# An interaction-and-tower kernel: a new order of work on the engines, and a ninth table picked by matmul for half of the batch

## The chip, the core and the metric

The kernel runs on one core of a Trainium2 chip, in one launch. The metric is the device time of the launch in microseconds (us). Five engines work side by side and meet only at semaphores: PE (TensorE, matmuls), DVE (VectorE), ACT (ScalarE), POOL (GpSimd) and SP (SyncE, which here only issues transfers).

## What is computed

A batch of 512 rows. Each row has 128 dense features and 26 indices, one for each of 26 tables of 128-wide vectors (1000, 1250, 12500 or 125000 rows).

```python
e = stack([tbl_f[ids[:, f]] for f in range(26)], axis=1)      # 512 x 26 x 128
sd = einsum('bfd,bd->bf', e, dense)
ss = einsum('bfd,bgd->bfg', e, e)
pairs = ss[:, iu, ju]                                         # f < g: 325 of them
h = concatenate([dense, sd, pairs, dense], axis=1)            # 512 x 607
h = maximum(h @ W_top1 + b_top1, 0)                           # 512 wide
h = maximum(h @ W_top2 + b_top2, 0)                           # 256 wide
y = h @ W_top3                                                # 512 x 1
```

All of it is in float32.

## The kernel before

The batch is cut into four tiles of 128 rows (t = 0 to 3). With the dense features as vector 0 there are 27 vectors a row (v = 0 to 26).

**Two ways to fetch a vector.** Eight small tables (`picks`, line 47) are picked by matmul for all 512 rows at once: the whole table is loaded to SBUF; the ids are spread over 125 partitions by a matmul (`spread`, L606 for DVE's copy, L609 for ACT's); DVE (L399) and ACT (L466, then L470) compare them with row numbers and so make one-hot columns; PE multiplies the table's high part (L635) and its low part (L644) with them. The high part is ACT's rounding of the table (L458); PE passes it through PSUM in chunks of four rows (`pass_high`, L617), and DVE subtracts that from the table to get the low part (L403). A table of 1250 rows has ten one-hots and three chunks, one of 1000 rows eight and two. ACT copies the result into `vecsT` (`place`, L479). The other 18 tables are gathered by POOL, one indirect DMA for each table and tile (L308, 72 in all, tile after tile, group after group).

**Groups.** The 19 vectors that are not picked form six groups (`GROUPS`): four of four, then two vectors, then one. PE transposes a group into one of two PSUM banks (`tp`, L530), even groups to bank 0, odd ones to bank 1; DVE copies bank 0 into `vecsT` and ACT bank 1 (`transposes`, L323 to L330; in tile 0 ACT copies all of them). PE waits for the gathers of the group and for the copy of the bank's last group.

**Per tile.** `products(t)` on PE (L542) makes all dot products of a row's vectors, 128 matmul records a tile, into `gram`. DVE and ACT each take half of them out to `Z` in 16 copies (L341; for tile 3 in 24, the first 8 of them after half of the products). Z of the odd tiles lies in `Wdb`, so it can be written only once `Wda` + `Wdb` has been added (L409, `wd_ready`). Layer 1 is a dense part (`layer1_dense`, L557) and a part on the products (`layer1_pairs`, L565, 32 records); DVE and ACT apply the activation (L377, L442). Layer 2 (L579, 16 records) and layer 3 (L587) follow, and DVE copies `y` (L413).

**Order.** Nothing is scheduled by a tool. Each engine's program is a list written by hand, and an engine does its list strictly in order. PE's list around the change: the pick loop with tile 0's transposes between the tables (`SETUP_GROUPS`), then tile 1's transposes and tile 0's products in turn, and so on, as printed below. `idle` (L517) issues matmuls whose result nobody uses: 12 of them (24 records) stand behind tile 2's first two groups. A wait in these lists is a `wait_ge` on a semaphore; `placed` counts ACT's copies of picked vectors, `gram_copied` the finished Z copies, `tp_copied` the copied groups, `h1_ready` and `h2_ready` the activations.

SP issues the table loads, five of them at once (`TB`), each later one when DVE has made the low part of the table whose buffer it takes; the loads of the layer weights `Wz` (60 DMAs) and `W2s` lie between and behind them on the same queue.

Of the kernel before, what the change touches and what calls it, by code (L numbers as in the profile page):

```python
# [5 lines left out]
ALU = mybir.AluOpType  # L6
ACT = mybir.ActivationFunctionType
# [4 lines left out]
P = 128  # L12
# [3 lines left out]
def dlrm_tower_kernel(nc, dense, ids, tables, W1, b1, W2, b2, W3, out):  # L16
# [30 lines left out]
    picks = [2, 9, 11, 18, 14, 17, 19, 23]  # L47
# [3 lines left out]
    R = max(RS)  # L51
    ON_ACT = [3 if n == 10 else 2 for n in RS]
# [14 lines left out]
    AT = {v: n for n, v in enumerate(gathered_vs[1:])}  # L67
    SLOTS = 3
# [17 lines left out]
    with ExitStack() as ctx:  # L86
# [32 lines left out]

        ids_all = sb("ids_all", [P, NT, F], U32)  # L120
# [36 lines left out]
        ids_spread_act = sem("ids_spread_act")  # L157
        hi_passed = sem("hi_passed")
# [42 lines left out]
        SETUP_GROUPS = [[], [], [0, 1], [2], [3], [4], [5]] + [[]] * (NPK - 7)  # L201

# [87 lines left out]
        def _(pool):  # L290
# [10 lines left out]
            for t in range(NT):  # L301
                for g, vs in enumerate(GROUPS):
# [3 lines left out]
                    for v in vs:  # L306
                        if v:
                            nc.gpsimd.indirect_dma_start(  # L308
                                vecs[:, t % SLOTS, AT[v], :], None, tables[v - 1],
                                bass.IndirectOffsetOnAxis(ids_all[:, t, v - 1:v], 0)).then_inc(gathered[t][g], 16)  # L310

        def copy_out(e, eng, copy, relu):


            def transposes(t, groups):
                for g in groups:
# [8 lines left out]
                    for n, v0, nv in runs(GROUPS[g]):  # L325
# [16 lines left out]


# [31 lines left out]
        def _(dve):  # L375
# [18 lines left out]
            for u in range(NPK):  # L394
# [6 lines left out]
                for n, (r, r1) in enumerate(CHUNKS[u]):  # L401
                    dve.wait_ge(hi_passed, chunks(u) + n + 1)
                    nc.vector.tensor_tensor(tab_lo[:, u % 2, r:r1], table[:, u % TB, r:r1],  # L403
                                            passed[(chunks(u) + n) % 2][:, 0:r1 - r], ALU.subtract).then_inc(lo_ready, 1)
# [3 lines left out]
            dve.wait_ge(wd_loaded, 32)  # L408
            nc.vector.tensor_tensor(Wda[:], Wda[:], Wdb[:], ALU.add).then_inc(wd_ready, 1)  # L409
# [18 lines left out]
            layer2(1)  # L428
            layer3(1)
            transposes(3, [4])  # L430
            layer1(2)
# [8 lines left out]
        def _(act):  # L440
# [19 lines left out]
            def one_hot(u):  # L460
                if u >= 2:
                    act.wait_ge(selected, u - 1)
                act.wait_ge(ids_spread_act, u + 1)
                rs = range(RS[u] - ON_ACT[u], RS[u])
                for r in rs:
                    nc.scalar.activation(onehot[:, u % 2, r, :], wanted_act, ACT.Abs,  # L466
                                         bias=row_neg[RS[u]][0:KP, r:r + 1]).then_inc(apart_ready, 1)
                for n, r in enumerate(rs):
                    act.wait_ge(apart_ready, made(u, True) + n + 1)
                    nc.scalar.activation(onehot[:, u % 2, r, :], onehot[:, u % 2, r, :].bitcast(F32), ACT.Relu,  # L470
                                         bias=1.0, scale=-1.0).then_inc(onehot_act, 1)

            def place(u):
# [3 lines left out]
                step = 1 if u == NPK - 1 else NT  # L477
                for t in range(0, NT, step):
# [4 lines left out]
            for u in range(NPK):  # L483
                one_hot(u)
                if u + 1 < NPK:
                    high_part(u + 1)
# [3 lines left out]
            place(NPK - 1)  # L490
            transposes(0, SETUP_GROUPS[NPK - 1])
# [13 lines left out]
            transposes(3, [3, 5])  # L505
            layer1(2)
            products(3)
# [5 lines left out]
        def _(pe):  # L513
# [6 lines left out]
            def transposes(t, groups):  # L520
                for g in groups:
# [5 lines left out]
                    pe.wait_ge(gathered[t][g], 16 * (len(GROUPS[g]) - (g == 0)))  # L527
                    for n, v in enumerate(GROUPS[g]):
                        src = vecs[:, t % SLOTS, AT[v], :] if v else dense_sb[:, t, :]
# [71 lines left out]
            def spread(u):  # L601
# [4 lines left out]
                nc.tensor.matmul(wanted_dve, one, idsT[:], start=True, stop=True).then_inc(ids_spread_dve, 1)  # L606
# [13 lines left out]
            spread(0)  # L620
            idle(tp[:, 1, :], 3, True)
            for u in range(NPK):
                if u >= 2:
                    pe.wait_ge(placed, u - 1)
                pe.wait_ge(hi_ready, u + 1)
                for n in range(2):
                    pass_high(u, n)

                on_dve = RS[u] - ON_ACT[u]
                for r in [*range(on_dve - 2), *range(on_dve, RS[u]), on_dve - 2, on_dve - 1]:  # L630
# [4 lines left out]
                    nc.tensor.matmul(mlp[:, u % 2, :], tab_hi[:, u % 2, r, :], onehot[:, u % 2, r, :],  # L635
                                     start=(r == 0), stop=False)
                if u + 1 < NPK:
                    spread(u + 1)
                for n in range(2, len(CHUNKS[u])):
                    pass_high(u, n)  # L640
                for r in range(RS[u]):
                    if r % CH == 0:
                        pe.wait_ge(lo_ready, chunks(u) + r // CH + 1)
                    last = nc.tensor.matmul(mlp[:, u % 2, :], tab_lo[:, u % 2, r, :], onehot[:, u % 2, r, :],  # L644
                                            start=False, stop=(r == RS[u] - 1))
                last.then_inc(selected, 1)
                if u == 0:
# [4 lines left out]
                transposes(0, SETUP_GROUPS[u])  # L652
            transposes(1, [0, 1])
# [66 lines left out]
```

## Time and profile before

| | us |
|---|---|
| time, median of 3 runs (lowest, highest) | 118.83 (118.64, 119.39) |
| the profiled execution's own time | 118.92 |
| its span, from the first instruction to the last | 116.9 |
| PE busy / DVE / ACT / POOL | 106.6 / 78.5 / 69.2 / 69.6 |
| mean granted TensorE clock | 0.985 of full |

The span is one execution as the hardware profiler saw it; the time of the execution has about 2 us more around it. Busy times are of that span, and engines overlap. A matmul's end is modelled and matmuls overlap, so the start of one row to the start of the next tells more than a row's own time. POOL's busy time is that of issuing gathers; the data land later.

### The profile page before, as it was taken

How to read it: one execution, taken by the hardware profiler on the slowest of the kernel's cores; microseconds unless marked ns; L12 is line 12 of the kernel's file. 1: busy time of each engine (PE TensorE's matmuls, PEld its weight loads, DVE VectorE, ACT ScalarE, POOL GpSimd, SP SyncE). 2: the span in 40 equal slices, each digit the busy share in tenths (PEclk: the TensorE clock that was granted, in tenths of full speed). 3: DMA queues.
4: the chain of work that ended last, by engine and by line, in shares of the span. 5: the costliest groups of instructions: out<-in, count | busy, mean ns of one | idle time of the engine just before them, and what ended most of it. 6: DMA issues, size and time to landing. Idle time of an engine off the chain costs nothing.

```text
span 116.9 us, 2731 instructions
## 1 busy us (share of the span) xinstructions
PE 106.6 (91%) x1054; PEld 89.1 (76%) x1054; DVE 78.5 (67%) x188; ACT 69.2 (59%) x170; POOL 69.6 (60%) x82
## 2 busy tenths in 40 slices
PE   4989999999999999999989159959999989999993
PEld 4755767786867677689979059959799869999991
DVE  5599999996999999953596300890199613099312
ACT  7386969799999798362594020870158431299021
POOL 3777777776776776777677677677677600000000
PEclk9999999999999999999999985999999999999999
DMA  3999999994347221212122122122121100000000
GB/s 62 307 290 241 250 285 240 221 246 145 97 119 238 77 75 45 50 52 60 50 56 56 45 63 55 45 60 58 45 69 49 45 22 0 6 8 0 0 0 1
DMA packets 5080, 11.21 MB, mean 96 GB/s; under 512 B 1806, under 2 KB 2326, under 8 KB 5019
## 3 DMA queue, kind: packets, MB, share of 16 engines
q1 hardware_dynamic: 2762, 6.32, 20.5%
q0 software_dynamic: 2304, 4.72, 16.0%
q8 instruction: 8, 0.13, 0.5%
q14 instruction: 6, 0.04, 0.1%
HBM read 11.03 MB, written 0.00 MB: 94 GB/s over the span
## 4 chain that ended last, share of the span: by engine, by line
POOL 41%; PE 29%; issue 14%; DVE 10%; DMA 4%
POOL vecs L308 41%; PE gram L542 9%; PE mlp L579 7%; DVE Wdb L341 4%; DVE Z L341 4%; PE tp L565 3%; PE mlp L565 3%; DMA vecs<-in_tbl_dram,ids_all 2%; PE tp L530 2%; DMA ids_all<-in_ids_dram 2%; PE tp L517 2%; PE mlp L587 1%; DVE vecsT L326 1%; PE mlp L557 1%; PE tp L557 1%
## 5 line engine op out<-in xcount | busy, mean ns | idle before, releaser
L308 POOL DMA_INDIRECT vecs<-in_tbl_dram,ids_all x72 | 68.5, 952 | 22.9 <-issue 21.6
L399 DVE TENSOR_SCALAR onehot<-gram,row_no 125x512 fp32r<-125x512 f32 x49 | 33.0, 743 | 0.9 <-PE gram L606 0.9
L542 PE MATMUL gram<-vecsT 128*64 128x54 f32 x512 | 18.4, 235 | 1.2 <-DVE vecsT L326 1.2
L542 PEld LDWEIGHTS gram<-vecsT 128*64 128x64 f32 x512 | 17.2, 149 | 2.7 <-DVE vecsT L326 1.5
L635 PE MATMUL mlp<-onehot,tab_hi 125*128 125x512 f32 x66 | 17.4, 399 | 0.4 <-DVE onehot L399 0.3
L341 DVE COPY Wdb<-gram 32x64 f32<-32x64 f32 (+4 forms) x40 | 10.2, 256 | 11.2 <-PE gram L542 10.6
L326 ACT COPY vecsT<-tp 128x128 f32<-128x128 f32 (+3 forms) x22 | 9.8, 507 | 13.0 <-PE tp L530 12.9
L644 PE MATMUL mlp<-onehot,tab_lo 125*128 125x512 f32 x66 | 17.2, 402 | 0.1
L635 PEld LDWEIGHTS mlp<-onehot,tab_hi 125*128 125x128 f32 x66 | 12.3, 188 | 4.7 <-DVE onehot L399 1.9
L644 PEld LDWEIGHTS mlp<-onehot,tab_lo 125*128 125x128 f32 x66 | 11.8, 188 | 4.7 <-DVE tab_lo L403 1.9
L530 PE MATMUL tp<-ident,vecs 128*128 128x128 f32 x72 | 10.9, 276 | 4.3 <-DMA vecs<-in_tbl_dram,ids_all 4.3
L466 ACT ACTIVATE onehot<-gram,row_neg 125x512 fp32r<-125x512 f32 x17 | 10.7, 686 | 4.1 <-PE gram L609 4.1
L341 ACT COPY Wdb<-gram 32x64 f32<-32x64 f32 (+4 forms) x40 | 9.5, 237 | 5.3 <-PE gram L542 4.7
L530 PEld LDWEIGHTS tp<-ident,vecs 128*128 128x128 f32 x72 | 8.2, 141 | 5.5 <-issue 4.7
L326 DVE COPY vecsT<-tp 128x256 f32<-128x256 f32 (+1 forms) x18 | 6.8, 433 | 7.1 <-PE tp L530 7.0
L403 DVE TENSOR_TENSOR tab_lo<-table,gram 125x512 fp32r<-125x512 f32 (+1 forms) x17 | 10.6, 664 | 0.9 <-PE gram L617 0.9
L341 ACT COPY Z<-gram 32x128 f32<-32x128 f32 (+3 forms) x32 | 8.3, 258 | 4.4 <-issue 3.4
L479 ACT COPY vecsT<-mlp 128x512 f32<-128x512 f32 (+1 forms) x11 | 8.9, 865 | 3.0 <-PE mlp L644 3.0
L458 ACT CAST tab_hi<-table 125x1024 fp32r<-125x1024 f32 (+1 forms) x8 | 8.6, 1073 | 2.3 <-DMA table<-in_tbl_dram 2.3
L341 DVE COPY Z<-gram 32x128 f32<-32x128 f32 (+3 forms) x32 | 9.0, 282 | 1.2 <-PE gram L542 0.8
L470 ACT ACTIVATE onehot<-onehot 125x512 fp32r<-125x512 f32 x17 | 9.7, 631 | 0.0
L579 PE MATMUL mlp<-h,W2s 128*128 128x128 f32 x64 | 8.1, 279 | 0.2 <-DVE h L377 0.2
(62 smaller groups left out, 109.4 us busy)
## 6 DMA issues: line engine op xcount, KB each, us to landing
table<-in_tbl_dram SPq DMA_DIRECT2D x7, 448.0 KB
vecs<-in_tbl_dram,ids_all POOLq DMA_INDIRECT x72, 3.4
table<-in_tbl_dram SPq DMA_DIRECT2D x1, 560.0 KB
W2s<-in_W_top_dram SPq DMA_DIRECT2D x1, 512.0 KB, 9.6
Wz<-in_W_top_dram SPq DMA_DIRECT2D x25, 16.0 KB
table<-in_tbl_dram SPq DMA_DIRECT2D x7, 52.0 KB
dense_sb<-in_r_dense_features_dram SPq DMA_DIRECT2D x1, 256.0 KB, 3.9
Wda<-in_W_top_dram SPq DMA_DIRECT2D x1, 256.0 KB, 9.8
```

What stands on the lines that cost most here:

```text
L308: nc.gpsimd.indirect_dma_start(vecs[:, t % SLOTS, AT[v], :], None, tables[v - 1], bass.IndirectOffsetOnAxis(ids_all[:, t, v - 1:v], 0)).th ...
L326: last = copy(vecsT[:, t, :, v0:v0 + nv], bank[:, n * P:(n + nv) * P].rearrange("d (v b) -> d b v", v=nv))
L341: return copy(Z[t % 2][QUAD * k:QUAD * k + n_rows, :, NM * j + m0:NM * j + m1], src[:, c:c + ZC, :])
L399: nc.vector.tensor_scalar(onehot[:, u % 2, r, :], wanted_dve, row_no[RS[u]][0:KP, r:r + 1], None, ALU.is_equal).then_inc(onehot_dve, 1)
L403: nc.vector.tensor_tensor(tab_lo[:, u % 2, r:r1], table[:, u % TB, r:r1], passed[(chunks(u) + n) % 2][:, 0:r1 - r], ALU.subtract).then_inc ...
L466: nc.scalar.activation(onehot[:, u % 2, r, :], wanted_act, ACT.Abs, bias=row_neg[RS[u]][0:KP, r:r + 1]).then_inc(apart_ready, 1)
L470: nc.scalar.activation(onehot[:, u % 2, r, :], onehot[:, u % 2, r, :].bitcast(F32), ACT.Relu, bias=1.0, scale=-1.0).then_inc(onehot_act, 1)
L530: last = nc.tensor.transpose(tp[:, e, n * P:(n + 1) * P], src, ident[:])
L542: last = nc.tensor.matmul(gram[CT * i:CT * (i + 1), m // MB, o:o + GC], vecsT[:, t, b:b + SM, :].rearrange("d b v -> d (b v)"), vecsT[:, t ...
L579: last = nc.tensor.matmul(l2_acc[e], W2s[:, n, e * P:(e + 1) * P], h1[:, n, :], start=(n == 0), stop=(n == N1T - 1))
L635: nc.tensor.matmul(mlp[:, u % 2, :], tab_hi[:, u % 2, r, :], onehot[:, u % 2, r, :], start=(r == 0), stop=False)
L644: last = nc.tensor.matmul(mlp[:, u % 2, :], tab_lo[:, u % 2, r, :], onehot[:, u % 2, r, :], start=False, stop=(r == RS[u] - 1))
```

## The change

The table of v = 12 (1250 rows) becomes a ninth pick, but only for tiles 2 and 3 (`LATE`, `LATE_T`); tiles 0 and 1 go on gathering it, into a spare buffer. The groups are then four of four, one, one; in tiles 0 and 1 the last group holds v = 26 and v = 12. The ninth table's high part, its passes through PSUM and its low part are made around the end of the eighth table; its ids are spread once only, and ACT copies those of tiles 2 and 3 to SBUF (`wanted_late`). Its one-hot columns, 256 wide instead of 512, are made from there by DVE and ACT between the copies of tile 1's groups, and PE's 20 matmuls with them stand behind tile 0's products. The idle matmuls go from 12 to 6. The lists of PE, DVE and ACT are reordered from tile 0's products to tile 3's products; behind those they are as before.

The core of the diff:

```diff
-    picks = [2, 9, 11, 18, 14, 17, 19, 23]
+    picks = [2, 9, 11, 18, 14, 17, 19, 23, 12]
+    LATE, LATE_T = NPK - 1, 2
+    LB = LATE_T * P
+    def group(t, g):
+        return GROUPS[g] + picks[LATE:] if t < LATE_T and g == NG - 1 else GROUPS[g]
+        wanted_late = zeros[0:KP, LB:B]
+        vecs_late = h2[0]
...
@@ products, on DVE and ACT
+                if t == 1:
+                    eng.wait_ge(wd_ready, 1)
...
@@ DVE
-            dve.wait_ge(wd_loaded, 32)
-            nc.vector.tensor_tensor(Wda[:], Wda[:], Wdb[:], ALU.add).then_inc(wd_ready, 1)
+            dve.wait_ge(selected, LATE - 1)
+            low_part(LATE)
+            def one_hot_late(first, last):
+                for r in range(first, last):
+                    nc.vector.tensor_scalar(onehot[:, LATE % 2, r, LB:B], wanted_late, row_no[RS[LATE]][0:KP, r:r + 1],
+                                            None, ALU.is_equal).then_inc(onehot_dve, 1)
-            transposes(1, range(NG))
+            transposes(1, [0])
+            dve.wait_ge(wanted_late_ready, 1)
+            one_hot_late(0, 3)
+            transposes(1, [2])
+            one_hot_late(3, RS[LATE] - ON_ACT[LATE])
+            transposes(1, [4])
             products(0)
-            transposes(2, [0, 2])
+            transposes(2, [0])
+            dve.wait_ge(wd_loaded, 32)
+            nc.vector.tensor_tensor(Wda[:], Wda[:], Wdb[:], ALU.add).then_inc(wd_ready, 1)
             products(1)
+            layer1(0)
+            transposes(2, [2])
+            layer2(0)
             transposes(2, [4])
-            layer1(0)
-            layer2(0)
             layer3(0)
-            transposes(3, [0])
             products(2)
             layer1(1)
+            transposes(3, [0])
+            layer2(1)
             transposes(3, [2])
-            layer2(1)
             layer3(1)
+            layer1(2)
             transposes(3, [4])
-            layer1(2)
             products(3)
...
@@ ACT
-            transposes(1, range(NG))
+            transposes(1, [1])
+            act.wait_ge(wanted_late_ready, 1)
+            columns(LATE, wanted_late, LB)
+            transposes(1, [3, 5])
             products(0)
-            transposes(2, [1, 3])
+            place(LATE)
+            transposes(2, [1])
             products(1)
+            layer1(0)
+            transposes(2, [3])
+            layer2(0)
             transposes(2, [5])
-            layer1(0)
-            layer2(0)
             products(2)
             layer1(1)
             transposes(3, [1])
             layer2(1)
-            transposes(3, [3, 5])
+            transposes(3, [3])
             layer1(2)
+            transposes(3, [5])
             products(3)
...
@@ PE, in the eighth table, between its high and its low part
+                spread(u + 1)
+                if u == LATE - 1:
+                    pe.wait_ge(hi_ready, LATE + 1)
+                    for n in range(2):
+                        pass_high(LATE, n)
                 pick_low(u, 0)
...
+            for n in range(2, len(CHUNKS[LATE])):
+                pass_high(LATE, n)
             transposes(1, [0, 1])
-            pe.wait_ge(wd_ready, 1)
-            pe.wait_ge(placed, NPK)
+            pe.wait_ge(placed, LATE)
             pe.wait_ge(pad_zeroed, 1)
+            pe.wait_ge(wanted_late_ready, 1)
+            pe.wait_ge(lo_ready, chunks(NPK))
             products(0, 0, M1)
             transposes(1, [2, 3])
             products(0, M1, M2)
             transposes(1, [4, 5])
             products(0, M2, NM)
-            pe.wait_ge(placed, NPK - 1 + NT)
+            pe.wait_ge(placed, LATE - 1 + NT)
+            pick_high(LATE, LB)
+            pick_low(LATE, LB)
+            transposes(2, [0, 1])
+            idle(mlp[:, 1, :], 6)
+            products(1, 0, NM)
+            pe.wait_ge(placed, LATE + NT)
+            pe.wait_ge(wd_ready, 1)
             layer1_dense(0)
-            transposes(2, [0, 1])
-            idle(mlp[:, 1, :], 12)
-            products(1, 0, M1)
-            transposes(2, [2, 3])
-            products(1, M1, NM)
             pe.wait_ge(wz_loaded, 16 * len(wz_parts()))
             pe.wait_ge(w2_loaded, 16)
             layer1_pairs(0, range(N1T))
+            transposes(2, [2, 3])
+            layer2(0)
             transposes(2, [4, 5])
-            products(2, 0, M1)
-            layer2(0)
-            products(2, M1, M2)
             layer3(0)
-            transposes(3, [0])
-            products(2, M2, NM)
+            products(2, 0, NM)
             layer1_dense(1)
             layer1_pairs(1, range(N1T))
-            transposes(3, [1, 2])
+            transposes(3, [0, 1])
             layer2(1)
-            transposes(3, [3])
+            transposes(3, [2])
             layer3(1)
             layer1_dense(2)
             layer1_pairs(2, [0, 1])
+            transposes(3, [3])
+            layer1_pairs(2, [2, 3])
             transposes(3, [4, 5])
-            layer1_pairs(2, [2, 3])
             products(3, 0, NM)
```

## Rows read from the trace of the kernel before

**Rows 1.** The page's chain that ended last, shares of the span by engine.

```profile
POOL 41%; PE 29%; issue 14%; DVE 10%; DMA 4%
```

**Rows 2.** The chain in order of time: start us, us, what.

```profile
65.90 2.52 DMA vecs<-in_tbl_dram,ids_all
```

**Rows 3.** Timeline of PE, middle: start, us, engine, line, operation, [idle before <-releaser].

```profile
68.55 0.63 PE L530 MATMUL tp<-ident,vecs 128*128 128x128 f32 x4 [3.90 <-DMA vecs<-in_tbl_dram,ids_all]
69.11 4.09 PE L542 MATMUL gram<-vecsT 128*64 128x54 f32 x80
```

**Rows 4.** Stretches: length, busy (instructions) of each engine, granted clock, DMA share, GB/s.

```profile
50.00:58.00 8.00, 8.00 (x157) 7.15 (x156) 3.41 (x11) 3.68 (x12) 6.17 (x7) 1.00 0.21 53
...
70.00:71.00 1.00, 1.00 (x24) 1.00 (x22) 0.00 (x0) 0.00 (x0) 0.69 (x2) 0.50 0.28 66
```

**Rows 5.** Timeline of PE, from tile 2's products on.

```profile
78.52 1.61 PE L542 MATMUL gram<-vecsT 128*64 128x54 f32 x48 [1.22 <-DVE vecsT L326]
...
86.76 3.74 PE L565 MATMUL mlp<-Wdb,Wz 128*128 128x128 f32 x32
...
91.52 2.02 PE L579 MATMUL mlp<-h,W2s 128*128 128x128 f32 x16 [0.15 <-DVE h L377]
...
93.91 0.60 PE L587 MATMUL mlp<-dense_sb,cols 128*1 128x128 f32 x4
...
99.95 3.94 PE L542 MATMUL gram<-vecsT 128*64 128x54 f32 x128
```

**Rows 6.** Timeline of PE, picks and tile 0's products.

```profile
27.14 0.39 PE L609 MATMUL gram<-idsT,ident_r 26*125 26x512 f32 x1
27.47 0.38 PE L617 MATMUL gram<-tab_hi,ident_r 125*125 125x256 f32 x1
...
46.05 0.70 PE L617 MATMUL gram<-tab_hi,ident_r 125*125 125x512 f32 x2
...
50.61 0.27 PE L530 MATMUL tp<-ident,dense_sb 128*128 128x128 f32 x1
...
51.58 1.61 PE L542 MATMUL gram<-vecsT 128*64 128x54 f32 x48
...
57.23 1.16 PE L557 MATMUL mlp<-denseT,Wda 128*128 128x128 f32 x8
```

**Rows 7.** Timeline of ACT, one-hots, the last placing, an activation.

```profile
39.09 1.27 ACT L466 ACTIVATE onehot<-gram,row_neg 125x512 fp32r<-125x512 f32 x2 [0.62 <-PE gram L609]
...
50.80 1.05 ACT L479 COPY vecsT<-mlp 128x128 f32<-128x128 f32 x4 [2.99 <-PE mlp L644]
...
100.06 0.63 ACT L442 ACTIVATE h<-mlp,cols 128x128 f32<-128x128 f32 x2 [1.38 <-PE mlp L565]
```

**Rows 8.** Timeline of SP's queue, the issue of W2.

```profile
33.30 0.40 SPq L284 DMA_DIRECT2D W2s<-in_W_top_dram  x1
```

**Rows 9.** The page's DMA issues: count, KB, us to landing.

```profile
W2s<-in_W_top_dram SPq DMA_DIRECT2D x1, 512.0 KB, 9.6
```

**Rows 10.** Timeline of all engines, DVE's work from SBUF and a gather.

```profile
2.90 0.78 DVE L389 COPY Wz<-h 128x512 f32<-128x512 f32 x2
...
49.12 0.69 DVE L409 TENSOR_TENSOR Wda<-Wda,Wdb 128x512 f32<-128x512 f32 x1
49.25 1.37 POOL L308 DMA_INDIRECT vecs<-in_tbl_dram,ids_all  x1 [0.30 <-issue]
```

**Rows 11.** The page's costliest groups: count | busy, mean ns | idle before, releaser.

```profile
L399 DVE TENSOR_SCALAR onehot<-gram,row_no 125x512 fp32r<-125x512 f32 x49 | 33.0, 743 | 0.9 <-PE gram L606 0.9
...
L635 PE MATMUL mlp<-onehot,tab_hi 125*128 125x512 f32 x66 | 17.4, 399 | 0.4 <-DVE onehot L399 0.3
```

**Rows 12.** Timeline of POOL, the gather that is the 70th.

```profile
89.61 0.94 POOL L308 DMA_INDIRECT vecs<-in_tbl_dram,ids_all  x1 [0.30 <-issue]
```

**Rows 13.** The tile vecs: from a gather's issue to its landing.

```profile
DMA to landing us min/median/max: 2.4/3.4/8.0
```

**Rows 14.** Timeline of DVE, tile 0's Z copies.

```profile
57.35 4.76 DVE L341 COPY Z<-gram 32x128 f32<-32x128 f32 x16 [0.76 <-PE gram L542]
```

More of the change, by code:

```diff
@@ L324, in transposes @@
                              bank[:, 0:P].rearrange("d (m j) -> d j m", j=GS))
-                    for n, v0, nv in runs(GROUPS[g]):
+                    for n, v0, nv in runs(group(t, g)):
                         last = copy(vecsT[:, t, :, v0:v0 + nv],
@@ L400, in _ @@
                                             None, ALU.is_equal).then_inc(onehot_dve, 1)
[L401 to L404, printed above, removed]
+                low_part(u)
                 if u == 1:
@@ L463, in one_hot, with columns @@
                 act.wait_ge(ids_spread_act, u + 1)
+                columns(u, wanted_act, 0)
+            def columns(u, wanted, b0):
                 rs = range(RS[u] - ON_ACT[u], RS[u])
                 for r in rs:
-                    nc.scalar.activation(onehot[:, u % 2, r, :], wanted_act, ACT.Abs,
+                    nc.scalar.activation(onehot[:, u % 2, r, b0:B], wanted, ACT.Abs,
                                          bias=row_neg[RS[u]][0:KP, r:r + 1]).then_inc(apart_ready, 1)
@@ L475, in place @@
                 act.wait_ge(selected, u + 1)
-                step = 1 if u == NPK - 1 else NT
-                for t in range(0, NT, step):
+                step = 1 if u == LATE - 1 else NT - LATE_T if u == LATE else NT
+                for t in range(LATE_T if u == LATE else 0, NT, step):
                     nc.scalar.copy(vecsT[:, t:t + step, :, picks[u]],
@@ L482, in _ @@
             high_part(0)
-            for u in range(NPK):
+            for u in range(LATE):
                 one_hot(u)
-                if u + 1 < NPK:
-                    high_part(u + 1)
+                high_part(u + 1)
                 if u >= 1:
@@ L605, in spread @@
                     pe.wait_ge(onehot_dve, made(u, False))
-                nc.tensor.matmul(wanted_dve, one, idsT[:], start=True, stop=True).then_inc(ids_spread_dve, 1)
+                if u != LATE:
+                    nc.tensor.matmul(wanted_dve, one, idsT[:], start=True, stop=True).then_inc(ids_spread_dve, 1)
                 if u:
@@ L618, in pass_high, with pick_high @@
                                  start=True, stop=True).then_inc(hi_passed, 1)
[L620 to L627, printed above, removed]
+            def pick_high(u, b0):
                 on_dve = RS[u] - ON_ACT[u]
@@ L634, in _, with pick_low @@
                         pe.wait_ge(onehot_act, made(u, True) + r - on_dve + 1)
-                    nc.tensor.matmul(mlp[:, u % 2, :], tab_hi[:, u % 2, r, :], onehot[:, u % 2, r, :],
+                    nc.tensor.matmul(mlp[:, u % 2, b0:B], tab_hi[:, u % 2, r, :], onehot[:, u % 2, r, b0:B],
                                      start=(r == 0), stop=False)
[L637 to L640, printed above, removed]
+            def pick_low(u, b0):
                 for r in range(RS[u]):
@@ L643, in _ @@
                         pe.wait_ge(lo_ready, chunks(u) + r // CH + 1)
-                    last = nc.tensor.matmul(mlp[:, u % 2, :], tab_lo[:, u % 2, r, :], onehot[:, u % 2, r, :],
+                    last = nc.tensor.matmul(mlp[:, u % 2, b0:B], tab_lo[:, u % 2, r, :], onehot[:, u % 2, r, b0:B],
                                             start=False, stop=(r == RS[u] - 1))
                 last.then_inc(selected, 1)
+            spread(0)
+            idle(tp[:, 1, :], 3, True)
+            for u in range(LATE):
+                if u >= 2:
+                    pe.wait_ge(placed, u - 1)
+                pe.wait_ge(hi_ready, u + 1)
+                for n in range(2):
+                    pass_high(u, n)
+                pick_high(u, 0)
+                spread(u + 1)
+                for n in range(2, len(CHUNKS[u])):
+                    pass_high(u, n)
+                if u == LATE - 1:
+                    pe.wait_ge(hi_ready, LATE + 1)
+                    for n in range(2):
+                        pass_high(LATE, n)
+                pick_low(u, 0)
                 if u == 0:
```

30 lines of the change are left out of this document (19 added, 11 removed).

## The prediction

> **What bounds the kernel now.** I read the chain of work that ended last first [rows 1]. POOL has the largest share, 41%: the chain follows POOL's gathers without a break until the 51st of 72, issued at 65.90, whose data land 2.52 us later, at 68.42 [rows 2]. From there TensorE (PE) carries the end. So the kernel has three parts: a picking part (to 51.58) in which PE is busy all the time; a middle in which PE waits for that gather; and a rest that runs at the pace of PE's own order. What the reader is to see in PE's timeline is the wait: the four transposes of tile 2's group 3 stand 3.90 us for the gather [rows 3]. Behind it comes a second loss. The 80 matmul records of tile 1's products that follow take 4.09 us [rows 3], and the view by stretches gives a granted clock of 0.50 there, the 1.2 GHz level [rows 4]. The 128 records of tile 3's products take 3.94 us [rows 5]; at that pace 80 take 2.46, so the half clock that followed the 3.90 us wait costs 1.6. A third loss is 1.22 us ahead of tile 2's products at 78.52, a wait for DVE's copy of the last transposed group [rows 5], which DVE starts only behind tile 1's Z copies.
>
> PE's rows overlap: the next one starts 0.06 to 0.17 us before a row has ended. Below I count from start to start, which is the row's time less that much.
>
> **The ninth pick in the setup.** It saves one gather per tile, but in tiles 2 and 3 only (tiles 0 and 1 still gather v=12), and POOL's order ahead of tile 2's group 3 is unchanged: its last gather stays the 51st. The waiting gather lands no earlier; what must end the wait is the order of PE's work.
> Ahead of tile 1's first transposes PE gets one spread of the ids (the row of 0.39 at 27.14, 0.33 to the next start), two 512-column passes (the pair at 46.05 is 0.70, so 0.55) and one 256-column pass (the row of 0.38 at 27.47, so 0.22) [rows 6]. Sum 1.10. PE is busy there, so all of it is on the path: products(0) start at 51.58 + 1.10 = 52.68 [rows 6]. The waits added in front of them have cover: ACT's cast of the ninth table, about 1.2 us, fits into the 2.99 us that ACT stands idle before 50.80 [rows 7]; DVE's last low part, 0.4 us, has the eight transposes beside it (0.97, 50.61 to 51.58 [rows 6]). On the SP queue one more table (two DMAs) goes in, and it waits for a low part of about 28 us; 30 weight loads and W2 are queued behind it. W2 was issued at 33.30 and lands 9.6 after that [rows 8, 9]; even 6 us later it lands at 49, and it is wanted at 68.
>
> **The late one-hot columns.** DVE makes seven and ACT three (two instructions each), of 256 columns, between the copies of tile 1, out of SBUF. No row has this form. On DVE two 512-column copies from SBUF to SBUF take 0.78 [rows 10], so a 256-column one takes not under 0.18; from above, the 512-column one-hots from PSUM take 33.0/49 = 0.67 each [rows 11]. I take 0.23, near the SBUF copy: 1.6 us. On ACT two 512-column ones take 1.27 [rows 7], so six instructions take at most 3.8; for half the columns I take 2.1. From 50 to 58 us DVE is busy 3.41 of 8.00 and ACT 3.68 [rows 4], so both fit beside PE and I cost them at nothing; at the upper ends (4.7 and 3.8) the Z copies would start about 1 us later.
> They may hold up POOL, though. The add for Wda, with both inputs in SBUF, runs 0.69 us from 49.12, and the gather issued beside it took 1.37 in place of 0.94 [rows 10, 12], 0.43 more. So between nothing and all of the 1.6 us may be added to every later gather; by that row's share (0.43 of 0.69) it is 1.0. The Trainium skill (SBUF — State Buffer, section "SBUF: two separate sides") says that a VectorE operation in a two-port mode keeps GpSimd from the shared port, so that it can't write gather descriptors for as long as the instruction runs; by that rule the delay would be the whole 1.6. The row agrees in sign, though its operation is one with two SBUF inputs.
> What is that delay worth? The gathers are issued every (89.61 - 65.90)/19 = 1.248 us [rows 2, 12] and land after 2.5 to 3.4 [rows 2, 13]. In the new order the 51st lands at 68.4 and is wanted at 72.2. The last one is now the 70th, issued at 89.61; it lands by 92.1 to 93.0 and is wanted at 93.9 (walk below). So 0.9 to 1.8 us of delay is free, and I cost it at nothing.
>
> **Tile 0's Z copies cover the late pick.** Products(0) end at 57.23 + 1.10 = 58.33 [rows 6], and DVE's and ACT's 16 copies each start at 58.45. DVE takes 4.76 [rows 14], to 63.21. Beside that PE runs the pick, 20 matmuls of 256 columns. The 512-column ones are 17.4/66 = 0.26 each [rows 11], so 20 cost at most 5.3. From below: layer 1's 32 records at 86.76 are 3.74, a pitch of 0.112 [rows 5], each with a weight load like these have: 2.24. I take 2.24, since half the columns of the first give about as much (0.13). Then eight transposes 0.97, and 12 records of idle matmuls at 0.112, 1.35. PE is free at 62.89, 0.3 before DVE; at the upper price at 65.9, 2.7 after it.
>
> **The walk from there, start to start.** Products(1): 63.27 to 67.14, 3.87 (the row of 3.94 [rows 5]) at full clock, nothing to wait for. Both Z copies: 67.25 to 72.01. PE meanwhile: dense part 1.00 (57.23 [rows 6]), pairs 3.57 (86.76 [rows 5]), to 71.71; eight transposes, to 72.68. Layer 1's activations end at 72.6, so layer 2 starts at once: 1.86 (91.52 [rows 5]), to 74.55. Two transposes, to 74.80. Layer 3 of tile 0 now has nothing but these between it and layer 2 and waits for ACT's activation: 75.12 to 75.65 (the row of 0.60 at 93.91 [rows 5]). Products(2): 75.65 to 79.52. Dense part 80.51, pairs 84.08, eight transposes 85.05, layer 2 86.90, four transposes 87.35, wait for the activation, layer 3 87.50 to 88.03. DVE copies group 2 first and y behind it, so the dense part of tile 2, which waits for y, starts at 88.85: a wait of 0.8. Then 89.84, half the pairs 91.63, four transposes 92.07, the other half 93.86, two transposes 94.10. Here is a new wait: groups 4 and 5 of tile 3 used to go between the halves of the pairs and now go behind them, and ACT copies group 5 only after two activations (0.63 for the two [rows 7], some 0.35 for the copy). Products(3) start at 94.97 in place of 99.95 [rows 5]. Behind that the order is the same in both kernels, 16.95 us to the end of the span.
>
> **Sum.** +1.10 in the setup; from products(0) to products(3) 42.29 in place of 48.37, -6.08; together -4.98. The profiled execution is 118.92 (span 116.9, and 2.0 around it), 0.09 above the median of 118.83. 118.92 - 4.98 = 113.94; I say 114.0.
>
> **Rivals.**
> Gathers late: the one-hots from SBUF delay POOL by the whole 1.6 (where the skill's rule leads) and the last gather takes 3.4 to land; tile 3's last transposes wait 0.7: 114.7. For it: the gather of 1.37. Against: one such row, and a slack of its size. 8 in 100.
> The clock falls again: half of the idle matmuls are gone, and there are new waits of 0.3 to 0.9. Each fall costs 1.6: 115.6. Against: the 1.22 wait before 78.52 had no fall behind it, only the 3.90 one did. 10 in 100.
> DVE and ACT bound it: one-hots or pick at their upper prices, or copies that lag PE at every tile: +1 to +2.7, 115 to 116.7. Against: the idle half of 50 to 58. 12 in 100.
> The gain doesn't arrive: a gather of tile 2 lands some 4 us later than I count, behind the more crowded weight loads, and PE stands in the middle as before: 118 to 119, within 1%. Against: the 2.52 at 65.90. 8 in 100.
> Slower: the 256-column picks run at the pace of the other fp32 matmuls, 2 x 0.112 per 128 columns, 0.45 each, 9.0 in place of 2.24, of which 0.3 is hidden: +6.4, 120.3. It is slower than before from about 0.35 each. Against: the 256-column pass is 0.38 in all, and 0.22 to the next start [rows 6]. 6 in 100.
>
> **How the numbers follow.** 56 in 100 for the forecast. The range is 113.0 to 116.4: below, the waits that I count for y and for group 5 (0.8 and 0.9) shrink by half; above, it reaches through the first two rivals and most of the third. About 1% (1.2 us) is what a measurement of this kernel tells from no change. Faster by over 1% are the forecast and the first three rivals, 0.86; within 1% 0.08; slower 0.06.
>
> **What the profile after would show.** Right: tile 2's group 3 transposed with no wait for a DMA; the 20 late picks between products(0) and tile 2's transposes at 0.11 each; products(1) as 128 records in one piece of 3.9 us at a granted clock of 1.00; products(0) 1.1 later than before, products(3) 5.0 earlier; a wait of about 0.8 before tile 2's dense part and of 0.9 before products(3). Wrong: a pitch above 0.16 in the late pick, a clock of 0.50 anywhere behind the first 10 us, a DMA that releases PE behind 52 us, or gathers stretched between 53 and 58 us by more than 1 us in sum.

## The result, and the profile after

The new kernel takes 114.94 us (median of 4; 114.37 to 115.76), the kernel before, run beside it, 119.11. The ratio is 0.9657 with a 95% interval of 0.9577 to 0.9736: faster. The forecast was 114.0 in a range of 113.0 to 116.4. The profiled execution is the longest of the four, 115.76 with a span of 114.0. The ratios here leave out executions over 1.5% above the fastest of their kernel; beside runs 5 to 8 these are six of the eleven of the kernel before, whose clock stayed up in three others (last section).

PE's timeline from tile 0's products on answers to [rows 3], [rows 5] and [rows 6]:

```profile
53.95 1.61 PE L584 MATMUL gram<-vecsT 128*64 128x54 f32 x48
...
59.60 1.46 PE L671 MATMUL mlp<-onehot,tab_hi 125*128 125x256 f32 x10
60.89 1.37 PE L678 MATMUL mlp<-onehot,tab_lo 125*128 125x256 f32 x10
...
64.58 3.94 PE L584 MATMUL gram<-vecsT 128*64 128x54 f32 x128
...
77.13 4.06 PE L584 MATMUL gram<-vecsT 128*64 128x54 f32 x128
...
90.56 1.16 PE L599 MATMUL mlp<-denseT,Wda 128*128 128x128 f32 x8 [0.78 <-DVE y L436]
...
96.91 4.00 PE L584 MATMUL gram<-vecsT 128*64 128x54 f32 x128 [0.96 <-ACT vecsT L338]
```

Tile 1's products are one piece of 128 records at full pace where [rows 3] had 80 in 4.09 behind a wait of 3.90. No row of PE behind 50 us waits for a DMA. The two waits left are the forecast ones, for `y` and for group 5's copy. The late pick is 20 matmuls from 59.60 to 62.10, 0.125 each. The chain has gone over from the gathers to PE, as the page's shares show beside [rows 1] (idle matmuls count as PE's work there):

```profile
PE 94%; DVE 1%; issue 1%; ACT 1%; POOL 1%; POOLq 0%
```

The view by stretches has a granted clock of 1.00 where [rows 4] has 0.50 a little later:

```profile
66.00:70.00 4.00, 4.00 (x100) 3.94 (x96) 1.71 (x6) 1.31 (x6) 3.09 (x4) 1.00 0.22 58
```

From products(0) to products(3) it is 42.96 us (53.95 to 96.91) against 48.37 before: 5.4 gained. But products(0) start 2.4 later than in [rows 6], and only 0.9 of that is the change's own. The rest lies in the first 12 us; PE's timeline there, of the new kernel:

```profile
6.13 1.65 PE L559 MATMUL tp<-ident 128*128 128x128 f32 x6
7.43 1.20 PE L660 MATMUL gram<-tab_hi,ident_r 125*125 125x512 f32 x2
8.43 3.18 PE L671 MATMUL mlp<-onehot,tab_hi 125*128 125x512 f32 x8
...
11.55 0.49 PE L649 MATMUL gram<-idsT,ident_r 26*125 26x512 f32 x1
...
12.20 2.09 PE L678 MATMUL mlp<-onehot,tab_lo 125*128 125x512 f32 x8
```

and of the kernel before:

```profile
5.62 0.94 PE L517 MATMUL tp<-ident 128*128 128x128 f32 x6
6.31 0.73 PE L617 MATMUL gram<-tab_hi,ident_r 125*125 125x512 f32 x2
6.88 0.67 PE L635 MATMUL mlp<-onehot,tab_hi 125*128 125x512 f32 x2
...
8.36 1.81 PE L635 MATMUL mlp<-onehot,tab_hi 125*128 125x512 f32 x5 [0.16 <-DVE onehot L399]
...
10.75 2.11 PE L644 MATMUL mlp<-onehot,tab_lo 125*128 125x512 f32 x8
```

From start to start the six idle matmuls take 1.30 in the new kernel and 0.69 before, the two passes 1.00 and 0.57: PE still ran at about half pace there, and before it did not. The new kernel's high part starts 1.55 later for that. It runs at 0.39 a matmul, 3.12 for eight. In the kernel before the same eight take 3.23, faster each, but with waits for DVE's one-hots between them, so 0.1 is made up again. The program is the same up to there.

### The profile page after: what moved, and what is told of

It reads as the page before. It is cut to its first block, busy times and chain, and to the rows that moved or that the text cites. A ratio compares the mean times of both kernels' runs of the same rounds, so it can differ in the third digit from the quotient of the medians.

```text
span 114.0 us, 2781 instructions
## 1 busy us (share of the span) xinstructions
PE 108.2 (95%) x1064; PEld 91.2 (80%) x1064; DVE 82.4 (72%) x198; ACT 74.0 (65%) x181; POOL 67.3 (59%) x80
## 4 chain that ended last, share of the span: by engine, by line
PE 94%; DVE 1%; issue 1%; ACT 1%; POOL 1%; POOLq 0%
PE mlp L671 16%; PE mlp L678 15%; PE gram L584 14%; PE mlp L607 9%; PE tp L572 7%; PE mlp L621 7%; PE tp L559 5%; PE gram L660 5%; PE gram L649 3%; PE tp L607 3%; PE mlp L599 3%; PE gram L652 2%; PE mlp L559 1%; PE tp L599 1%; PE mlp L629 1%; DVE vecsT L338 1%
## 5 line engine op out<-in xcount | busy, mean ns | idle before, releaser
L320 POOL DMA_INDIRECT vecs<-in_tbl_dram,ids_all x68 | 64.3, 946 | 21.7 <-issue 20.4
L671 PE MATMUL mlp<-onehot,tab_hi 125*128 125x512 f32 (+1 forms) x76 | 19.2, 398 | 0.0
L678 PE MATMUL mlp<-onehot,tab_lo 125*128 125x512 f32 (+1 forms) x76 | 18.4, 386 | 0.0
L671 PEld LDWEIGHTS mlp<-onehot,tab_hi 125*128 125x128 f32 x76 | 14.6, 201 | 3.7 <-DVE onehot L420 0.2
L584 PEld LDWEIGHTS gram<-vecsT 128*64 128x64 f32 x512 | 15.7, 138 | 2.3 <-DVE vecsT L338 1.5
L584 PE MATMUL gram<-vecsT 128*64 128x54 f32 x512 | 16.4, 223 | 1.2 <-ACT vecsT L338 1.0
L412 DVE TENSOR_TENSOR tab_lo<-table,gram 125x512 fp32r<-125x512 f32 (+1 forms) x20 | 12.3, 652 | 2.2 <-PE gram L660 2.2
L489 ACT CAST tab_hi<-table 125x1024 fp32r<-125x1024 f32 (+1 forms) x9 | 9.9, 1097 | 2.4 <-DMA table<-in_tbl_dram 2.4
L514 ACT COPY vecsT<-mlp 128x512 f32<-128x512 f32 (+2 forms) x12 | 9.5, 845 | 2.2 <-PE mlp L678 2.1
L504 ACT ACTIVATE onehot<-onehot 125x512 fp32r<-125x512 f32 (+1 forms) x20 | 10.8, 600 | 0.0
```

The lines of the kernel that those rows point to most:

```text
L320: nc.gpsimd.indirect_dma_start(vecs[:, t % SLOTS, AT[v], :] if v in AT else vecs_late[:, t, :], None, tables[v - 1], bass.IndirectOffsetOn ...
L504: nc.scalar.activation(onehot[:, u % 2, r, b0:B], onehot[:, u % 2, r, b0:B].bitcast(F32), ACT.Relu, bias=1.0, scale=-1.0).then_inc(onehot_ ...
L584: last = nc.tensor.matmul(gram[CT * i:CT * (i + 1), m // MB, o:o + GC], vecsT[:, t, b:b + SM, :].rearrange("d b v -> d (b v)"), vecsT[:, t ...
L671: nc.tensor.matmul(mlp[:, u % 2, b0:B], tab_hi[:, u % 2, r, :], onehot[:, u % 2, r, b0:B], start=(r == 0), stop=False)
L678: last = nc.tensor.matmul(mlp[:, u % 2, b0:B], tab_lo[:, u % 2, r, :], onehot[:, u % 2, r, b0:B], start=False, stop=(r == RS[u] - 1))
```

## The experiments

Each was timed beside the kernel before, whose medians are 118.93 beside runs 1 to 4, 118.52 beside 5 to 8 and 118.68 beside 9 to 12. The new kernel itself was timed beside runs 5 to 8 alone; elsewhere it is compared by its other medians (114.94, and 115.21 in run 5). "Walk" is the time from products(0) to products(3) in its trace (before 48.37, new 42.96).

**1. The clock alone, in the kernel before.**

```diff
             products(1, 0, M1)
-            transposes(2, [2, 3])
+            transposes(2, [2])
+            idle(mlp[:, 1, :], 15)
+            transposes(2, [3])
```

> The kernel before with 15 idle matmuls (30 records, 3.4 us) put between the transposes of tile 2's groups 2 and 3, so that PE works through most of the 3.9 us wait. Theory (the wait lets the clock fall, and that costs 1.6 us by the rows 69.11 and 99.95 of before): the wait for the gather stays in the sense that the transposes still start at 68.5, but the 80 records behind take 2.5 instead of 4.1, and the time is 118.9 - 1.6 = 117.3. Rival (the half clock has nothing to do with the wait): no change, 118.9.

117.44 us, ratio 0.9889 (0.9856 to 0.9923). Its PE timeline:

```profile
64.60 3.51 PE L517 MATMUL mlp<-ident 128*128 128x128 f32 x30
68.59 0.63 PE L530 MATMUL tp<-ident,vecs 128*128 128x128 f32 x4 [0.48 <-DMA vecs<-in_tbl_dram,ids_all]
69.15 2.54 PE L542 MATMUL gram<-vecsT 128*64 128x54 f32 x80
```

The transposes start when they did, the 80 records take 2.54 in place of 4.09. So the half clock was a consequence of the wait and cost 1.5 us where it came.

**2. The order alone, with eight picks.** The kernel before with the new lists of PE, DVE and ACT, 12 idle matmuls:

```diff
-            layer1_dense(0)
             transposes(2, [0, 1])
             idle(mlp[:, 1, :], 12)
-            products(1, 0, M1)
-            transposes(2, [2, 3])
-            products(1, M1, NM)
+            products(1, 0, NM)
+            layer1_dense(0)
...
```

> The kernel before with the new order of PE, DVE and ACT from tile 0's products on, but eight picks, 72 gathers and 12 idle matmuls. Theory (the order brings the gain, the ninth pick only pays for itself): 0.9 to 1.1 us of setup saved against the new kernel, but two more gathers at the end: tile 3's last one is issued at 92.1, lands at 94.6 to 95.8 and is wanted near 93.5, so PE waits 1 to 2 us for a DMA ahead of products(3); 115.0 to 116.0 in all. Rival (the ninth pick is needed for the gain): the middle wait for the 51st gather comes back, 117.5 or more.

114.81 us, ratio 0.9699 (0.9613 to 0.9784); walk 42.99. The order brings all of the gain. The DMA wait ahead of products(3) is there but small, 0.23, since in this execution the setup too ran late (products(0) at 52.99):

```profile
95.02 0.30 PE L533 MATMUL tp<-ident,vecs 128*128 128x128 f32 x1 [0.23 <-DMA vecs<-in_tbl_dram,ids_all]
```

Three of its four times lie within 0.01 us at a mean granted clock of 1.00. The fourth is 116.40 at 0.985, so the clock can still fall under this order; where it did, no trace shows.

**3. The ninth pick, the rest of the order as before.** Only tile 0's dense part stays behind products(1), and the addition for Wda ahead of the late one-hots. From PE's list:

```diff
             idle(mlp[:, 1, :], 6)
-            products(1, 0, NM)
+            products(1, 0, M1)
+            transposes(2, [2, 3])
+            products(1, M1, NM)
...
-            transposes(2, [2, 3])
-            layer2(0)
             transposes(2, [4, 5])
+            products(2, 0, M1)
+            layer2(0)
+            products(2, M1, M2)
             layer3(0)
-            products(2, 0, NM)
+            transposes(3, [0])
+            products(2, M2, NM)
...
```

> The new kernel with the ninth pick, but with the order of the kernel before as far as the pick's PSUM bank allows (tile 2's groups 2 and 3 inside products(1); layer 2 inside products(2); tile 3's groups as before; only the dense part of tile 0 stays behind products(1)). Theory (order brings the gain): the wait for the 51st gather returns, shorter, about 2 us because setup and pick have pushed PE later; tile 2's products at about 76.3, time 116 to 117. If the clock also falls behind that wait, 118. Rival (the pick brings it): 114.9 as the new kernel.

116.97 us, ratio 0.9839 (0.9787 to 0.9891); walk 44.39. PE waits 1.48 for the 51st gather, and the 80 records behind take 2.54.

**4. One move undone in the new kernel.** Tile 2's groups 2 and 3 go back into products(1), and their copies on DVE and ACT ahead of the Z copies.

```diff
-            products(1, 0, NM)
+            products(1, 0, M1)
+            transposes(2, [2, 3])
+            products(1, M1, NM)
...
             layer1_pairs(0, range(N1T))
-            transposes(2, [2, 3])
             layer2(0)
...
```

> The new kernel with one move undone: tile 2's groups 2 and 3 are transposed again inside products(1). Theory: PE waits for the 51st gather (landing 68.0) for 1.4 to 2.8 us depending on how late the setup is, and the time rises by that: 116.3 to 117.7; 1.6 more if the clock falls. Rival (the gain comes from the other moves): 115.

118.37 us, ratio 0.9955 (0.9931 to 0.9980); walk 46.72. Undoing this one move loses 3.4 of the 4.2 us, in two waits. Its PE timeline:

```profile
52.84 1.61 PE L583 MATMUL gram<-vecsT 128*64 128x54 f32 x48
...
68.17 0.63 PE L571 MATMUL tp<-ident,vecs 128*128 128x128 f32 x4 [2.50 <-DMA vecs<-in_tbl_dram,ids_all]
68.73 2.54 PE L583 MATMUL gram<-vecsT 128*64 128x54 f32 x80
...
76.95 2.02 PE L620 MATMUL mlp<-h,W2s 128*128 128x128 f32 x16 [1.01 <-DVE h L392]
```

The wait of 2.50 is as expected; the clock doesn't fall behind it, in none of the ten executions (1.00 each). 1.01 more is lost ahead of layer 2, which now has no transposes in front of it to cover DVE's activation. That was not in the expectation, and it is why the time is 0.7 above its upper end; so the removed wait itself is worth 2.5 here, and the last 1.0 is a cost of going back. Here the setup is not late: products(0) at 52.84.

**5. The new kernel again.**

> The new kernel unchanged, as the measure for the others of this call: 114.4 to 115.8 as before. Its executions differ by 1.4 us; if that comes from the first 12 us (PE's clock rising earlier or later at the start), the trace shows the first high parts of the first table at a pitch of either 0.21 or 0.40 and products(0) at 52.8 or 54.0.

115.21 us (114.31 to 115.68). Products(0) at 54.03, with the first high parts at the slow pace.

**6. y first.**

```diff
-            transposes(3, [2])
             layer3(1)
+            transposes(3, [2])
```

> The new kernel; DVE copies y of tile 1 before it copies tile 3's group 2. Theory (the wait of 0.78 ahead of tile 2's dense part is DVE's order and lies on the path): dense part 0.5 earlier, time 0.5 less than the new kernel's, 114.3. Rival (the time is given back at the next wait, for group 5's copy or a gather): no change.

115.06 us (114.00 to 115.45), against 115.21 of run 5: times alone can't tell them apart. In the traces the wait ahead of the dense part is 0.45 in place of 0.79 and the walk 42.51 in place of 42.86: 0.35 where 0.5 was expected, and none of it is given back.

**7. Both moves.** Run 6, and tile 3's groups 4 and 5 ahead of the last quarter of the pairs:

```diff
-            layer1_pairs(2, [2, 3])
-            transposes(3, [4, 5])
+            layer1_pairs(2, [2])
+            transposes(3, [4, 5])
+            layer1_pairs(2, [3])
@@ ACT
             transposes(3, [3])
-            layer1(2)
             transposes(3, [5])
+            layer1(2)
```

> The new kernel with y first, and with tile 3's groups 4 and 5 transposed before the last quarter of tile 2's pairs; ACT copies group 5 before its activations. Theory (both waits lie on the path): 0.5 + 1.1 = 1.6 less than the new kernel's 114.8, 113.2. Rival (the last gather, issued at 89.2, now ends a wait): 0.5 to 1.0 less only, with a DMA as releaser of PE near 92.

113.93 us (113.08 to 114.64), ratio 0.9703 (0.9613 to 0.9792) to the kernel before, where the new kernel beside it has 0.9784. The walk is 41.69, 1.17 less than run 5's; 1.6 was expected of both moves. Products(3) start straight behind the pairs:

```profile
93.08 0.46 PE L572 MATMUL tp<-ident,vecs 128*128 128x128 f32 x2
93.37 1.06 PE L607 MATMUL mlp<-Z,Wz 128*128 128x128 f32 x8
94.36 3.94 PE L584 MATMUL gram<-vecsT 128*64 128x54 f32 x128
```

By medians it is the fastest of all the kernels here, 1.3 us under the new one.

**8. The same two moves with eight picks** (run 2's kernel, run 7's edits).

> The same two moves on the kernel with the new order but eight picks and 72 gathers. Theory (the ninth pick is worth something only once PE is ahead of the gathers): the 72nd gather, issued at 91.7 and landing at 94.2 to 95.4, holds PE; 114.3 to 115.3, so 1 to 2 us slower than the same moves with the ninth pick. Rival (the ninth pick is worth nothing): equal to it, 113.2.

114.39 us (114.29 to 114.77), 0.5 more than run 7 where 1 to 2 was expected; walk 43.75. Here the last gathers do hold PE:

```profile
93.07 0.41 PE L533 MATMUL tp<-ident,vecs 128*128 128x128 f32 x2 [0.66 <-DMA vecs<-in_tbl_dram,ids_all]
94.29 0.30 PE L533 MATMUL tp<-ident,vecs 128*128 128x128 f32 x1 [0.82 <-DMA vecs<-in_tbl_dram,ids_all]
```

The walk is 2.06 longer than run 7's, and 0.94 of that is paid back by the shorter setup (products(0) at 51.73 against 52.67). So the ninth pick has no value in the change as it stands (run 2), and once PE is ahead of the gathers one of about 1.1 by these two traces, which both start early, and of 0.5 by the medians, as run 7's times spread over 1.6 and these over 0.5.

**9. No idle matmuls.**

```diff
-            idle(mlp[:, 1, :], 6)
```

> The new kernel without the six idle matmuls ahead of products(1). Theory (PE ends there before DVE's Z copies, so the idle matmuls are hidden, and a wait of 1.6 us is too short to bring the half clock, as those of 1.5 and 2.5 us in the two kernels with the group moved back were): products(1) start as before, 10.7 after products(0), their 128 records take 3.9, time as the new kernel's. Rival (the idle matmuls keep the clock up): products(1) at half the pace, time up by 1.6 or more.

114.75 us; products(1) 10.64 behind products(0) (new 10.63), the 128 records 3.87 from start to start, granted clock 1.00. In place of the idle matmuls PE waits 1.45 for DVE's Z copies.

**10. Twelve idle matmuls.**

```diff
-            idle(mlp[:, 1, :], 6)
+            idle(mlp[:, 1, :], 12)
```

> The new kernel with 12 idle matmuls instead of six ahead of products(1): 1.35 us more work for PE in the time of tile 0's Z copies. Theory (PE is free 0.2 to 0.3 us before DVE there, so the late pick of 2.5 us just fits): products(1) start 1.1 later, time up by 1.0 to 1.1. Rival (there is more cover than that): no change.

116.71 us. Products(1) start 11.81 behind products(0), 1.18 later than in the new kernel: the cover was used up to 0.2 us. Another 0.44 is a pause within products(2) for which the trace shows no releaser; what it is stays open. Together they are 1.6, and the median is 1.5 to 1.8 above the new kernel's.

**11. Four gathers more**, into a buffer that nobody reads.

```diff
+                if t == NT - 1:
+                    pool.wait_ge(lo_ready, chunks(NPK))
+                for n in range(4 if t == NT - 1 else 0):
+                    nc.gpsimd.indirect_dma_start(
+                        table[:, n, 0, :], None, tables[24],
+                        bass.IndirectOffsetOnAxis(ids_all[0:KP, t, 24:25], 0)).then_inc(extra, 16)
...
```

> The new kernel with four more gathers on POOL ahead of tile 3's, into a buffer nobody reads: all of tile 3's gathers come 5.0 us later, the last is issued at 94.2 instead of 89.2 and lands near 96.7; tile 3's group 3 lands at 94.2 or later. Theory (the gathers no longer bound the new kernel, and have about 1.0 to 2.5 us to spare): of the 5.0, 1 to 2.5 reach the end, and a DMA is the releaser of PE in tile 3's groups 3 to 5. Rival A (the gathers still bound it): all 5. Rival B (much more to spare): nothing.

119.66 us, more than expected; walk 46.81, 3.85 over the new kernel's, in an execution at a mean clock of 0.985 (two of the four had 0.971). The wait comes one group earlier than expected, at tile 3's group 2, and the clock falls behind it and the wait for y that follows. Its PE timeline:

```profile
90.80 0.63 PE L580 MATMUL tp<-ident,vecs 128*128 128x128 f32 x4 [2.29 <-DMA vecs<-in_tbl_dram,ids_all]
91.36 0.60 PE L637 MATMUL mlp<-dense_sb,cols 128*1 128x128 f32 x4
92.74 2.08 PE L607 MATMUL mlp<-denseT,Wda 128*128 128x128 f32 x8 [0.78 <-DVE y L444]
94.60 2.42 PE L615 MATMUL mlp<-Z,Wz 128*128 128x128 f32 x16
```

and its stretches:

```profile
94.00:96.00 2.00, 2.00 (x13) 2.00 (x13) 0.00 (x0) 0.00 (x0) 1.39 (x3) 0.60 0.11 33
```

The dense part takes 1.86 in place of 1.00 and the half of the pairs 2.26 in place of 1.79: 1.33 for the clock. The transposes start 2.46 after layer 2's last start-to-start end (86.48 + 1.86). Of a delay of 5.3 (the group's last gather is issued at 88.23 in place of 82.94) 2.46 arrives there, so the group had 2.8 to spare at this pace of PE.

**12. DVE at work from SBUF beside the gathers.**

```diff
+            for n in range(3):
+                nc.vector.tensor_tensor(table[:, n, 0:4, :], table[:, 3, 0:4, :], table[:, 3, 4:8, :], ALU.add)
             products(1)
...
             layer3(0)
+            for n, r in ((0, 4), (1, 4), (2, 4), (4, 4), (4, 0)):
+                nc.vector.tensor_copy(table[:, n, r:r + 4, :], table[:, 3, 0:4, :])
```

> The new kernel with DVE work added where DVE waits: three additions of two SBUF tensors (125x512) behind the Wda addition, near 66.4 to 68.4, and five copies from SBUF to SBUF (125x512) behind y of tile 0, near 77.4 to 79.3. Theory (an addition of two SBUF inputs holds up a gather that POOL starts while it runs, as at 49.25 of the kernel before; a copy does it too): the two gathers that start in the additions take 1.2 to 2.0 instead of 0.94, and those in the copies likewise. Rival (only two SBUF inputs do it, as the late one-hots stretched none): copies leave 0.94. The time stays, as the gathers have 1 us or more to spare.

114.81 us, within the new kernel's 114.31 to 115.76. Its timeline of all engines:

```profile
65.60 0.94 POOL L320 DMA_INDIRECT vecs<-in_tbl_dram,ids_all  x1 [0.30 <-issue]
65.64 1.94 DVE L450 TENSOR_TENSOR table<-table 125x512 f32<-125x512 f32 x3
66.85 0.94 POOL L320 DMA_INDIRECT vecs<-in_tbl_dram,ids_all  x1 [0.30 <-issue]
...
76.60 1.74 DVE L458 COPY table<-table 125x512 f32<-125x512 f32 x5
76.84 2.32 POOL L320 DMA_INDIRECT vecs<-in_tbl_dram,ids_all  x1 [0.30 <-issue]
```

The copies held one gather for 1.38 us, nearly to the end of the fifth. The additions held none, against the expectation.

## Why the prediction was right, and where it missed

**What bounds the kernel, and what the wait costs.** Right. Run 4 puts the wait back and loses 3.4 of the 4.2 us that the change brings, 1.0 of it in a new wait; run 1 confirms the clock's share, 1.5 measured for 1.6. The prediction took the fall of the clock as given, though. In 4 of 18 executions of the kernel before, beside runs 5 to 12, the mean granted clock stayed at 1.00, and these took 116.73 to 116.97 where the others took 118.40 to 119.39. Against those four the new kernel gains 1.5 to 2.0, not 4.2.

**The ninth pick in the setup: 1.10.** Over by 0.2. From the first low part to products(0) it is 40.83 before (10.75 to 51.58) and 41.75 after (12.20 to 53.95): 0.92. The added rows themselves take the 1.10, in other shares: the spread 0.41, two passes 0.57, the third 0.12. What the sum left out is that the eighth table's high and low part, with these rows behind them, run 0.12 and 0.09 shorter to the next start (1.95 for 2.07, 1.86 for 1.95).

**Products(0) at 52.68.** Missed by 1.27 in the profiled execution, and this is the largest error. The step took the first 10 us of the one trace of before as given. Without the slow start it held: products(0) at 52.84 and 52.67 in runs 4 and 7; with it, 53.95 and 54.03. In the kernel before this hardly matters, by its own rows: products(0) could be over a microsecond later and the transposes would still start at 68.55, when the gather lands. The removed wait had been a buffer. Kernels in which PE still waits for gathers behind the setup have narrow spreads at a clock of 1.00 (run 2 0.01 us over three times, run 3 0.26 over four, run 4 0.34 over ten, run 8 0.48 over six), the new one 1.4. Run 1 spreads over 1.4 too; the 0.48 left of its wait is less than a late start. The kernel before, at 3.90, spreads over 1.2 (118.17 to 119.40 beside runs 1 to 4), but there the granted clock goes with the time: 0.985 up to 119.02, 0.971 from 119.19. That the slow start is what spreads the new kernel's times was not tested by itself; traces with both starts and times with that spread speak for it.

**The late one-hots hidden, the late pick covered.** Right. DVE's seven one-hots take 0.30 each, not 0.23, which costs nothing; the pick 0.125 a matmul, not 0.112. Cover was said to be 0.3 us above the work; run 10 measures 0.2 (1.35 added, 1.18 arrive), run 9 that the idle matmuls do nothing.

**The walk.** -6.08 predicted, 48.37 - 42.96 = -5.41 measured; the 0.67 is spread over small terms. The waits came out at 0.78 and 0.96 for 0.8 and 0.9. The largest of the small terms, 0.24, stands beside the second wait: products(3) start 1.35 behind the start of the last two transposes and not 1.11. ACT's rows there are

```profile
95.76 0.62 ACT L473 ACTIVATE h<-mlp,cols 128x128 f32<-128x128 f32 x2 [1.02 <-PE mlp L607]
96.28 0.37 ACT L338 COPY vecsT<-tp 128x128 f32<-128x128 f32 x1
```

so the activations and the copy have the forecast size, and what was left out are the 0.20 before them and the 0.26 from the copy's end to PE. Both waits lay on the path, as runs 6 and 7 show.

**Sum in the profiled execution**: 113.94 predicted, 115.76 measured. Of the 2.1 by which the span exceeds the forecast one (111.9), 1.45 lie ahead of the first low part, -0.18 in the setup, 0.67 in the walk and 0.14 behind it (17.09 for 16.95). So products(3) start 3.0 earlier than before, not the 5.0 of the forecast, and the time lies in the range because the range was wider than the terms that missed; that 1.45 of them would come from the start was not among its reasons.

**The gathers' slack.** Right that it is enough, too small in size and wrong in place. The forecast gave the last gather 0.9 to 1.8. In the new kernel it is issued at 89.18 and its transposes start at 95.56; with the 2.5 to 3.4 that the forecast has for landing, that leaves 3.0 to 3.9. Run 11 shows 2.8 at tile 3's group 2, the first to bind. With fewer gathers taken off (run 8), the last ones bind.

**The rivals.** Gathers late: the mechanism is real (run 12), but neither the 1.6 nor the 1.0 of the prediction came. In the new kernel's trace the gather issued within three late one-hots, at 55.48, took 0.94. The most that any trace shows is 0.12: in run 12 a gather issued at 54.24, 0.07 behind their start, took 1.06. Clock falls again: not in the ten executions of the new kernel, nor without the idle matmuls (run 9); with eight picks once in four (run 2). DVE and ACT as the bound, at the upper prices: no, though DVE's Z copies are what products(1) start on (run 9). The gain doesn't arrive: no, PE waits for no DMA. Slower through slow 256-column matmuls: no. By the prediction's own terms that would need 0.38 each, not 0.35 (4.98 + 0.3 + 2.24 over 20).

## What to carry to other kernels

Before crediting a change with two parts, time each alone: here the reordering did everything, and the extra pick earned more than its setup cost only after two further moves had put PE ahead of the gathers. A wait that is removed also stops absorbing what comes late before it, so by these traces the new kernel's time carries its setup's variation, and a forecast from one trace should range over it. When transposes are moved behind other work, look at what the copies behind them then wait for, and split the work in front (the last quarter of the pairs here, with ACT's copy ahead of its activations, was worth 0.8 us).

## What was not expected of the hardware

**A wait and the clock.** Behind waits of 1.48 (run 3) and 2.50 (run 4) the matmuls ran at full pace (80 records in 2.54), behind one of 3.90 the granted clock was 0.50. In run 11 a wait of 2.29 (2.46 from start to start) was followed by two rows at full pace, then by the wait of 0.78 for y, and behind that the granted clock was 0.50 from 93 to 95 us. Whether the second wait made the difference to run 4 was not tested. Nor does the long wait always bring the fall: the four executions of the kernel before with a mean clock of 1.00 are the same program. Their times, 1.4 to 1.9 below the shortest of those with a fall beside them, agree with the 1.5 of run 1, but no trace of one was kept, so how long PE waited in them is not known.

**PE's start.** Between 5.5 and 11 us PE ran at about half pace in some executions and not in others, and the granted clock of the stretch is given as 1.00 all the same, here in the new kernel's trace:

```profile
0.00:10.00 10.00, 8.29 (x28) 6.67 (x29) 7.15 (x15) 6.83 (x11) 6.67 (x16) 1.00 0.80 210
```

So the pitch of equal matmuls has to be read there, not the clock: the six idle matmuls at 6.13 take 1.30 to the next start, those of the kernel before 0.69.

**DVE and gather issue.** A gather that POOL starts shortly after DVE has begun an addition of two SBUF tensors is stretched, and the less the later it starts: 0.43 more at 0.13 us behind the addition's start (before), 0.29 at 0.25 (run 4), 0.13 at 0.41 (run 10), nothing at 0.56 (run 12). One that starts 0.01 or 0.06 before the addition (runs 8 and 9) is not stretched. In the timelines of run 4,

```profile
66.58 0.67 DVE L449 TENSOR_TENSOR Wda<-Wda,Wdb 128x512 f32<-128x512 f32 x1
66.83 1.23 POOL L320 DMA_INDIRECT vecs<-in_tbl_dram,ids_all  x1 [0.30 <-issue]
```

and of run 10:

```profile
65.03 0.66 DVE L448 TENSOR_TENSOR Wda<-Wda,Wdb 128x512 f32<-128x512 f32 x1
65.44 1.07 POOL L320 DMA_INDIRECT vecs<-in_tbl_dram,ids_all  x1 [0.30 <-issue]
```

Start and stretch add up to 0.54 to 0.57 in all six traces with a stretch, of an addition of 0.66 to 0.69, as if the gather were held until near its end. The Trainium skill (SBUF — State Buffer, section "SBUF: two separate sides") has the port held for the whole instruction; run 12's copies agree, 1.38 us across five of them, and nothing got through between two. There start and stretch are 0.24 and 1.38, which ends 0.12 before the five copies (1.74) do. Why its three additions let the gather at 66.85 pass is open.
